# Delta-rule layer: unrolled score and W stages, moved transfers and norms, and 48 constant matmuls in front of both stages

**Profile.** How to read it: one execution, slowest core, us unless ns; L and a number is a source line. 1 busy time by engine, 2 the same in 40 slices (tenths; PEclk the granted TensorE clock), 3 DMA queues, 4 the chain that set the end, 5 groups by cost and what they waited for, 6 DMA issues and landing times. The chain is left out here.

```text
span 1637.5 us, 51189 instructions
## 1 busy us (share of the span) xinstructions
PE 1246.5 (76%) x17173; PEld 894.4 (55%) x17174; DVE 861.3 (53%) x3038; ACT 567.4 (35%) x1479; POOL 618.7 (38%) x684
## 2 busy tenths in 40 slices
PE   5760644888444829999999997088899999489994
PEld 2450534776332307777777775056576666256663
DVE  3450584746889004454545453653666664456664
ACT  3510211433431103333333332233454554433333
POOL 0030011463137744666666666154011112153443
PEclk9855555998755969999999999589899999799997
DMA  2049430000013759999999765500000000200001
GB/s 82 0 113 72 22 116 3 0 7 0 17 41 128 246 198 284 248 232 230 238 236 230 124 109 75 180 1 1 2 2 2 2 2 2 77 1 0 0 0 52
DMA packets 120955, 138.18 MB, mean 84 GB/s; under 512 B 43680, under 2 KB 105504, under 8 KB 120608
## 3 DMA queue, kind: packets, MB, share of 16 engines
q1 hardware_dynamic: 67920, 78.22, 18.9%
q0 software_dynamic: 27648, 34.21, 12.6%
q10 hardware_dynamic: 25296, 24.58, 5.2%
HBM read 140.61 MB, written 56.12 MB: 120 GB/s over the span
## 5 line engine op out<-in xcount | busy, mean ns | idle before, releaser
L1334 POOL DMA_INDIRECT sum_dram<-ex_y,ex_idx x160 | 249.0, 1556 | 161.9 <-DVE ex_y L1453 105.9
L1394 PE MATMUL ex_p_gv<-ex_w,ex_xt 128*128 x640 | 217.3, 462 | 0.0
L1405 PE MATMUL ex_p_y<-ex_w,ex_ht 128*128 x640 | 164.1, 379 | 0.0
L1448 DVE TENSOR_TENSOR ex_h<-ex_sg,ex_p_gv 128x176 f32<-128x176 f32 x160 | 54.1, 338 | 182.5 <-ACT ex_sg L1427 182.5
L1405 PEld LDWEIGHTS ex_p_y<-ex_w,ex_ht 128*128 128x128 f32 x640 | 121.5, 190 | 41.6
L1394 PEld LDWEIGHTS ex_p_gv<-ex_w,ex_xt 128*128 128x128 f32 x640 | 109.7, 192 | 34.4 <-issue 0.9
L1773 ACT ACTIVATE at_pt<-at_p_r 128x1024 f32<-128x1024 f32 (+3 forms) x128 | 89.9, 703 | 99.9 <-PE at_p_r L1850 93.7
L1726 POOL TENSOR_SCALAR_AFFINE_SELECT at_pt<-at_pt 128x512 f32<-128x512 f32 x64 | 40.6, 634 | 215.8 <-ACT at_pt L1773 215.8
L1164 POOL DMA_INDIRECT xs_dram<-ro_rows,ro_posu x96 | 93.4, 973 | 48.8 <-issue 27.4
L1850 PE MATMUL at_p_r<-at_q,ad_kt 32*128 32x128 f32 x1280 | 107.1, 295 | 0.4 <-ACT at_pt L1773 0.2
L1432 ACT ACTIVATE ex_ht<-ex_p_h 128x256 f32<-128x256 f32 x160 | 61.3, 383 | 126.1 <-PE ex_p_h L1371 126.1
(11 more groups left out here) (265 smaller groups left out, 2688.0 us busy)
## 6 DMA issues: line engine op xcount, KB each, us to landing
ex_w<-in_w_x SPq DMA_DIRECT2D x160, 608.0 KB
ex_xs<-xs_dram ACTq DMA_DIRECT2D x160, 134.5 KB, 3.8
xs_dram<-zeros SPq DMA_DIRECT2D x65, 134.5 KB, 3.1
sum_dram<-zeros SPq DMA_DIRECT2D x8, 538.0 KB, 4.5
kvb_dram<-kvb SPq DMA_DIRECT2D x4, 1024.0 KB
mkv<-kvb_dram SPq DMA_DIRECT2D x64, 64.0 KB, 6.9
cb_more<-sum_dram SPq DMA_DIRECT2D x8, 512.0 KB
sum_dram<-ex_y,ex_idx POOLq DMA_INDIRECT x160, 4.6
```

The source lines that it names most:

```text
L1334: pool.indirect_dma_start(sum_dram[k % NS], bass.IndirectOffsetOnAxis(idx[k % YB][:, 0:1], 0), y[k % YB][:, :], None, compute_op=ALU.add). ...
L1394: last = pe.matmul(p_gv[k % 2][:, 0:2 * FE], xt[:, k % 2, c, :], w_[:, ds(w, 1), c * 2 * FE:(c + 1) * 2 * FE].rearrange("p o f -> p (o f)" ...
L1405: last = pe.matmul(p_y[k % 2][:, 0:D], ht[:, k % 2, c, :], w_[:, ds(w, 1), own].rearrange("p o f -> p (o f)"), start=c == 0, stop=c == KF - 1)
```

**Old kernel.**

| | before |
|---|---|
| time, median of 3 runs | 1639.15 us (1638.36 to 1641.8) |
| the profiled execution | 1639.28 us, span 1637.5 us |
| TensorE matmul busy | 1246.5 us (76% of the span) |
| VectorE busy | 861.3 us (53%) |
| ScalarE busy | 567.4 us (35%) |
| GpSimd busy | 618.7 us (38%) |
| 64 transfers that bring keys and values back | issued from 117.54 us on |

**Task.**

```python
# x: [4, 512, 256]
x = x + layernorm(delta_attention(layernorm(x)))
# inside delta_attention: q, k, v, beta from x; k and q have unit length in each head
S_t = S_{t-1} + k_t (beta_t * (v_t - S_{t-1}^T k_t))^T ;  o_t = S_t^T q_t
o = o * rsqrt(mean(o * o, per head) + 1e-5) * o_norm_weight
return o @ Wo
# then a routed FFN of 64 experts, a softmax attention and a gated FFN
```

**Change tried.** Seven things change. The diagonal tiles of beta are built on GpSimd in the project stage, and their 32 matmuls stand ahead of the transposes in the layout stage. Of the 64 transfers back, 32 are issued by SyncE in the scores stage, 16 by SyncE and 16 by ScalarE in the invert stage, and TensorE waits for all of them in the W stage. In the scores, ScalarE expands the keys in two halves, the copy of keys and queries is gone, and TensorE's instructions are unrolled over all 32 chunks. In the W stage, the copy of keys, values and scores is gone, VectorE expands the inverse instead of GpSimd, VectorE and ScalarE expand half of W each, and TensorE is unrolled. 48 bfloat16 matmuls of constants, 128x128 by 128 columns, stand in front of both of these stages. In the out stage, the root and the reciprocal are taken on one value per head and token, and 8 matmuls for each batch spread the result over the head's 16 rows.

```diff
+        @block.gpsimd
+        def _(pool):
+            def diagonal(n, k):
+                pool.wait_ge(b_out, n + 3)
+                pool.tensor_tensor(spare(n), beta[:, ds(n, 1), :].rearrange("p o h -> p (o h)").unsqueeze(2)
+                                   .to_broadcast([P, H, C]),
+                                   st.c("eye16").unsqueeze(1).to_broadcast([P, H, C]), ALU.mult).then_inc(bx_ok, 1)
+
+            pipeline(pool, NT, 2, (0, diagonal))
+
...
         @block.tensor
         def _(pe):
             pe.sem_inc(t_ps, 2)
-            pe.sem_inc(bt_ps, 2)
+            for n in range(NT):
+                b, tb = divmod(n, TB)
+                for hg in range(HG):
+                    last = pe.matmul(p_b[:, b * HG + hg, tb * CT:(tb + 1) * CT], spare(n)[:, hg * HP:(hg + 1) * HP, :],
+                                     st.c("heads"), start=True, stop=True)
+            last.then_inc(bt_ps, 1)
             with pe.Fori(0, TB) as tb:
                 for b in range(B):
                     n, u = tb * B + b, b % 2
-                    pe.wait_ge(bx_ok, n + 1)
-                    for hg in range(HG):
-                        last = pe.matmul(p_b[:, b * HG + hg, ds(tb * CT, CT)], bx[:, u, hg * HP:(hg + 1) * HP, :],
-                                         st.c("heads"), start=True, stop=True)
...
             with pool.Fori(0, TB) as tb:
                 for b in range(B):
                     n, u, t = tb * B + b, b % 2, tb + b * TB
-                    pool.wait_ge(bt_ps, n + 1)
-                    pool.tensor_tensor(bx[:, u], beta[:, ds(t, 1), :].rearrange("p o h -> p (o h)").unsqueeze(2)
-                                       .to_broadcast([P, H, C]),
-                                       st.c("eye16").unsqueeze(1).to_broadcast([P, H, C]), ALU.mult).then_inc(bx_ok, 1)
                     pool.wait_ge(n_ok, 2 * n + 1)
...
                              kvb[:, :, :, :].rearrange("p (b t) h w -> p b t (h w)", b=B)[:, :, tb, :]
-                             ).then_inc(st_d, 16)
-            sp.wait_ge(st_d, 16 * TB)
-            back = kvb_dram.rearrange("(b c j) (g h) w -> h j c b g w", b=B, j=C, g=HG)
-            for h in range(HP):
-                for b in range(B):
-                    for hg in range(HG):
-                        sp.dma_start(mkv[h * C:(h + 1) * C, :, b * HG + hg, C:C + KVW],
-                                     back[h, :, :, b, hg, :]).then_inc(mkv_ld, 16)
+                             ).then_inc(stored, 16)
+
+
+def read_back(eng, kvb_dram, mkv, mkv_ld, heads):
+
+    rows = kvb_dram.rearrange("(b c j) (g h) w -> h j c b g w", b=B, j=C, g=HG)
+    for h in heads:
+        for b in range(B):
+            for hg in range(HG):
+                eng.dma_start(mkv[h * C:(h + 1) * C, :, b * HG + hg, C:C + KVW],
+                              rows[h, :, :, b, hg, :]).then_inc(mkv_ld, 16)
+
+
+def warm_up(st, pe, bank):
+
+    for _ in range(48):
+        pe.matmul(bank, st.cb[:, 0, :], st.cb[:, 2, :], start=True, stop=True)
...
+        @block.sync
+        def _(sp):
+            sp.wait_ge(stored, 16 * TB)
+            read_back(sp, kvb_dram, mkv, mkv_ld, range(HP // 2))
+
         @block.scalar
         def _(act):
-            def copy_kq(n, u):
+            def expand_k(n, u):
                 act.wait_ge(s_ps, n + 1)
-                act.activation(kq[:, u], kqt[:, ds(n, 1), :, :, :].rearrange("p o g s i -> p (o g) s i"),
-                               ACT.Copy).then_inc(kq_ok, 1)
-
-            pipeline(act, NC_, 2, (0, copy_kq))
+                for s in range(2):
+                    act.activation(kbd[:, u, :, s, :], kqt[:, ds(n, 1), :, 0, :].rearrange("p o g d -> p (o g) d"),
+                                   ACT.Identity, scale=st.c("pair")[:, s:s + 1]).then_inc(kbd_ok, 1)
+
+            pipeline(act, NC_, 2, (0, expand_k))
...
         @block.vector
         def _(dve):
-            def expand_k(n, u):
-                dve.wait_ge(s_ps, n + 1)
-                expand(st, dve, kbd[:, u], kqt[:, ds(n, 1), :, 0, :].rearrange("p o g d -> p (o g) d"), kbd_ok)
...
-            pipeline(dve, NC_, 2, (0, expand_k), (1, take))
+            pipeline(dve, NC_, 2, (0, take))
         @block.tensor
         def _(pe):
             pe.sem_inc(s_ps, 2)
-            pe.sem_inc(m_out, 2)
-
-            def scores(n, u):
-                pe.wait_ge(kbd_ok, n + 1)
-                pe.wait_ge(kq_ok, n + 1)
-                pe.wait_ge(m_out, n + 1)
+            warm_up(st, pe, p_s[1][:, 0, P:2 * P])
+
+            for n in range(NC_):
+                u = n % 2
+                pe.wait_ge(kbd_ok, 2 * n + 2)
+                if n > 1:
+                    pe.wait_ge(m_out, n - 1)
                 pe.sem_inc(begun, 1)
                 for g, q in tiles():
-                    last = pe.matmul(p_s[u][q, g, 0:2 * C], kbd[q, u, g, :, :], kq[q, u, g, :, :],
+                    last = pe.matmul(p_s[u][q, g, 0:2 * C], kbd[q, u, g, :, :], kqt[q, n, g, :, :],
                                      start=True, stop=True)
                 last.then_inc(s_ps, 1)
-            pipeline(pe, NC_, 2, (0, scores))
...
         @block.sync
         def _(sp):
+            read_back(sp, kvb_dram, mkv, mkv_ld, range(HP // 2, 3 * HP // 4))
             w = zeros.shape[1]
...
         def _(act):
             for n in range(0, 2 * NB, 2):
                 spread(act, n, out_a)
+            read_back(act, kvb_dram, mkv, mkv_ld, range(3 * HP // 4, HP))
...
-        @block.gpsimd
-        def _(pool):
-            def expand_t(n, u):
-                pool.wait_ge(w_ps, n + 1)
-                expand(st, pool, tbd[:, u], att_c[:, :, :, ds(n, 1)].rearrange("p g j o -> p g (j o)"), tb_ok)
-
-            pipeline(pool, NC_, 2, (0, expand_t))
...
         @block.scalar
         def _(act):
-            act.sem_inc(wk_ok, 2)
-            act.sem_inc(wv_out, 1)
-            act.wait_ge(mkv_ld, 16 * HP * G)
-
-            def copy_mk(n, u):
-                act.wait_ge(x_ps, n + 1)
-                act.activation(mk[:, u], mkv[:, ds(n, 1), :, 0:C + 2 * DH].rearrange("p o g w -> p (o g) w"),
-                               ACT.Copy).then_inc(mk_ok, 1)
+            act.sem_inc(wk_dve, 2)
+            act.sem_inc(wv_out, 2)
             def take_w(n, u):
                 act.wait_ge(w_ps, n + 3)
-                act.wait_ge(wk_ok, n + 1)
-                act.activation(wc[:, u % 2], p_w[:, :, 0:DH], ACT.Copy).then_inc(w_out, 1)
+                act.wait_ge(wv_out, n + 1)
+                act.wait_ge(wk_dve, n + 1)
+                act.activation(wc[:, u], p_w[:, :, 0:2 * DH], ACT.Copy).then_inc(w_out, 1)
+
+            def keep_v(n, u):
                 act.activation(mkv[:, ds(n, 1), :, C + DH:C + 2 * DH].rearrange("p o g v -> p (o g) v"),
-                               p_w[:, :, DH:2 * DH], ACT.Copy).then_inc(wv_out, 1)
-
-            pipeline(act, NC_, 4, (0, copy_mk), (1, take_w))
+                               wc[:, u, :, DH:2 * DH], ACT.Copy).then_inc(wv_out, 1)
+
+            def expand_w(n, u):
+                act.wait_ge(w_out, n + 1)
+                act.wait_ge(x_ps, n + 3)
+                act.activation(wkd[:, u, :, 1, :], wc[:, u, :, 0:DH], ACT.Identity,
+                               scale=st.c("pair")[:, 1:2]).then_inc(wk_act, 1)
+
+            pipeline(act, NC_, 2, (0, take_w), (1, keep_v), (0, expand_w))
         @block.vector
         def _(dve):
             dve.sem_inc(x_ps, 4)
+            def expand_t(n, u):
+                dve.wait_ge(w_ps, n + 1)
+                expand(st, dve, tbd[:, u], att_c[:, :, :, ds(n, 1)].rearrange("p g j o -> p g (j o)"), tb_ok)
+
             def expand_w(n, u):
                 dve.wait_ge(w_out, n + 1)
                 dve.wait_ge(x_ps, n + 3)
-                expand(st, dve, wkd[:, u % 2], wc[:, u % 2], wk_ok)
+                dve.tensor_scalar(wkd[:, u, :, 0, :], wc[:, u, :, 0:DH], st.c("pair")[:, 0:1], None,
+                                  ALU.mult).then_inc(wk_dve, 1)
             def take_x(n, u):
                 dve.wait_ge(x_ps, n + 5)
@@ -707,33 +723,36 @@
                 dve.tensor_tensor(dst[:, :, 1, :], st.c("eye16").unsqueeze(1).to_broadcast([P, G, DH]),
                                   p_x[:, :, C:2 * C], ALU.subtract).then_inc(i_out, 1)
-            pipeline(dve, NC_, 4, (1, expand_w), (2, take_x))
+            pipeline(dve, NC_, 2, (0, expand_t), (1, expand_w), (2, take_x))
         @block.tensor
         def _(pe):
             pe.sem_inc(w_ps, 2)
-            pe.sem_inc(i_out, 1)
+            warm_up(st, pe, p_x[:, 0, P:2 * P])
+            pe.wait_ge(mkv_ld, 16 * HP * G)
             def w_part(n, u):
                 pe.wait_ge(tb_ok, n + 1)
-                pe.wait_ge(mk_ok, n + 1)
-                pe.wait_ge(wv_out, n + 1)
+                if n > 0:
+                    pe.wait_ge(w_out, n)
                 pe.sem_inc(begun, 1)
                 for g, q in tiles():
```

(133 more changed lines are left out.)

5 lines of the change are left out of this document (2 added, 3 removed).

**Predicted.** The prediction blamed idle time behind SyncE's 64 transfers, and half clock in scores and W. Minus 57 (idle), 7 (scores), 20 (W) and 5 (layout) makes 89 us off 1639, so 1550 us, range 1532 to 1574.

**After the run.** Run time went up by 2.2%.

The kernel after took 1676.53 us (median of 4 runs, 1673.58 to 1679.62) against 1640.47 us for the kernel before on the same chip, a ratio of 1.022 with a 95% interval of 1.0196 to 1.0244. It is 36 us slower, where 89 us less had been forecast. The table splits both profiled executions, whose spans are 1637.5 and 1677.9 us, by the start of the first instruction of each stage.

A forecast was written before the change was run, and what follows sets the result against it.

The forecast's parts named there:

- the idle stretch between layout and scores: Between layout and scores: moving SyncE's 64 transfers ends nearly all of VectorE's 57.96 us idle time, minus 57 us, surest term.
- W's slow chunks of the kernel before: W stage: 3.7 us a chunk was read as half clock, 1.65 us as full, some 74 us in all.
- a full clock from the start: W stage: with copies gone, 1.5 us a chunk plus 4 us of constants, about 54 us; minus 20 us.
- the scores at 0.85 us a chunk: Scores stage, unrolled and warmed: 32 chunks save 12 us, constants cost about 4; minus 7 us taken.
- 1.5 us a chunk of W: W stage: the chunk time expected with the copies gone and full clock, against 1.65 us read at full clock.
- The constants: Before scores and W: cost about 4 us in each; warmed scores and a full clock from W's start were expected.
- Layout: Layout stage: the beta matmuls move into TensorE's idle time, minus 5 us.
- The out stage: Out stage: 6.55 us of reciprocals a batch go, TensorE gets about 32 more records a batch; taken as 0.
- the slow supply of unrolled code: Unrolled TensorE code: 20 ns more for each of 6144 matmul records adds 123 us, about 1673 us; slower 0.02.

**Why the prediction was wrong.**

The main cause: both unrolled stages are bound by the supply of TensorE's instructions. Unrolled over 32 chunks, the scores and W stages hold 4096 and 8192 TensorE instructions, each met once; they arrive in 16 and 32 blocks of 256, one every 3.4 to 4.2 us, or 5.0 to 6.5 us while the transfers of keys and values run. TensorE works a block off in about 2.3 us at half clock and then stands still for 1.1 to 2.2 us, or up to 5.0 us under the transfers. The scores went from 41.7 to 77.0 us and W from 73.0 to 127.6 us, which is 89.9 us, more than the 56.6 us that the moved transfers gave back. With TensorE's code put back into loops, with the same matmuls, transfers and constants but reading the same few chunks each time, the kernel took 1583.9 us instead of 1676.5, and the two stages 38.1 and 75.4 us. It is not the clock: a looped scores stage at a granted clock of 0.50 took 42.0 us, and at the start of the unrolled W, at full clock, the blocks still came 4.05 us apart.

- The prediction said that the idle stretch between layout and scores, 57.5 us behind the issue of 64 transfers, would go nearly whole. Right: it went by 56.6 us.
- It took W's slow chunks of the kernel before, 3.7 us each, for chunks at half clock, and concluded that a full clock from the start, brought by the constants, would give 1.5 us for every chunk. This is the step that failed; the sum had no term for the supply of code at all. Those chunks are the first pass through the code, before the loop repeats. The trace before has these packets of instructions in W, seven of them up to 282 us while the 8 first chunks of 256 instructions run, and one at 293 us:

```profile
q8 instruction: 8, 0.13, 0.8%
```

And its timeline shows the last stops and the chunks behind them:

```profile
280.45 0.59 PE L732 MATMUL dw_p_x<-dw_mk,dw_wkd 32*32 32x32 f32 x27 [1.74 <-issue]
...
284.59 0.65 PE L732 MATMUL dw_p_x<-dw_mk,dw_wkd 32*32 32x32 f32 x32 [2.05 <-issue]
...
286.40 1.08 PE L732 MATMUL dw_p_x<-dw_mk,dw_wkd 32*32 32x32 f32 x64
...
288.34 1.07 PE L732 MATMUL dw_p_x<-dw_mk,dw_wkd 32*32 32x32 f32 x64
```

A chunk fell from 4.1 us (280.45 to 284.59) to 1.9 us (286.40 to 288.34) while 64 records still took 1.07 us, the time at half clock; the full clock followed 5 to 6 us later. With two chunks in the loop body instead of four, and 4 packets instead of 8, W fell from 75.4 to 69.3 us. The half clock came with the stops and was not what made a chunk last 3.7 us. Had the row been read so, 32 chunks at 3.7 us would have given 118 us for W, close to the 127.6 measured.

- It forecast 12 us less, and 4 us of constants, for the scores at 0.85 us a chunk; they grew by 35.3 us, and 34.2 us of waits of TensorE for issue stand in the trace. Where the code was looped, the granted clock was 0.95 and a chunk took 0.98 us, so the lighter stage itself would have been worth about 3.6 us with its constants (41.7 to 38.1).
- It expected 1.5 us a chunk of W from dropping the copies. With looped code a chunk at full clock took 1.67 us, against 1.70 us in the kernel before, so next to nothing came of that.
- The constants: about 4 us was near the 4.7 us that they took; what they should buy was not there. Without them the kernel after took 12.7 us less, and the kernel with both stage bodies of before 7.0 us less. In the unrolled W they did bring the full clock, and it was lost again by the fourth chunk.
- Layout was to gain 5 us and gained 0.8. The idle time was too short for what was moved into it. The 64 records of beta's matmuls ran for 13.79 us, as this row of the timeline after shows, and the first transposes came at 88.98 us, 6.8 us after their input was ready; counted from the start of the stage, they began at 13.8 us instead of 7.3 us:

```profile
75.33 13.79 PE L437 MATMUL dl_p_b<-cst,mkv 128*128 128x8 f32 x64 [3.67 <-PEq L129]
```

- The out stage was to stay as long as it was and became 2.6 us shorter.
- It named the slow supply of unrolled code as the strongest way to end slower, at 20 ns for each matmul record and 1673 us, and gave it 2 chances in 100. The measured 204.6 us of both stages are 117 us more than the 88 us forecast for them, over 6144 records 19 ns each. The mechanism was named and its size was near; the 20 ns came from no row, so that it came so near is luck. The chance was far too low, as the stops in the W stage of the kernel before already showed the mechanism.

The Trainium skill, page Runtime: NRT & Kernel Launch, section Instruction fetch mechanics, says that instructions come in blocks of 16 KiB, 256 instructions, and that the next block is fetched while the current one runs, so that a border is "mostly hidden". The size agrees with this trace, 16 packets for 4096 instructions, and so does the fetch during the block: away from the other transfers, each packet began 1.0 to 1.8 us after TensorE had resumed. That the border is hidden does not: it cost 1.1 to 2.2 us here, and more under other transfers. By that page's rule the unrolled scores would have kept their 41.7 us or less.

The same section of the Trainium skill says that TensorE's instruction memory holds 128 KiB. A body of four W chunks is 1024 instructions, 64 KiB at 16 KB for 256, and once it repeats the trace before shows a single packet of instructions, at 293 us, and none between 300 and 320 us, which agrees.

The trace after shows how the 3.4 to 4.2 us are made up. Away from the other transfers, a packet began in that distance from TensorE's resumption, took 0.9 to 1.5 us, and TensorE resumed in most cases 1.2 to 1.6 us after its end. From the start of a packet to the next resumption that is 2.2 to 2.8 us, and TensorE had worked off what it held before that was over. Of the first five packets in the scores, under the transfers, four took 2.1 to 2.3 us. What stays open is why a packet does not start sooner, and what the time between its end and TensorE's next instruction is spent on. No run here changed that. A kernel unrolled only in one of the two stages was not tried either.

**What to carry to other kernels.**

When a stage issues many small instructions, count them before unrolling: here 256 TensorE instructions came every 3.4 to 4.2 us, and 128 small matmuls with their loads were 2.3 us of work at half clock and less at full. A loop body that repeats brought a single packet of instructions after its first pass and no stop for it, at the price of a wait of about 0.4 us at each return to its start, and a smaller body had a shorter first pass. The moved transfers were worth it: with the stage bodies of before and without constants, the kernel took 61 us less than before. A wait for "issue" that comes back every 256 instructions, with a packet of the instruction queue at each, is the sign to look for; a low clock beside it can be its result.

**What the runs showed of the hardware.**

- Blocks of TensorE instructions came 3.4 to 4.2 us apart with no other transfers, at half clock and at full, and 5.0 to 6.5 us apart while SyncE's transfers of 64 KB in small pieces ran. Moving those transfers away shortened the scores by 10.9 us.
- Two loops with the same matmuls kept different clocks: with a chunk of the scores each 0.98 us the granted clock was 0.95 over the stage, with one each 1.2 to 1.3 us it was 0.50 to 0.62, the 0.62 with 48 constant matmuls in front.
- The full clock came back by itself 5 to 6 us after TensorE's stops had ended, in the W stage of the looped kernel and of the kernel before.
- In the W stage of the two kernels with looped code and fixed data, TensorE waited about 0.4 us for issue each time that the loop body began again.
